# A graph layer's input transposed by DMA instead of on TensorE, and the first passes' loads and splits reordered

## The chip, the cores and the metric

The kernel runs on one core of a Trainium2 chip. The metric is the device time of one execution in microseconds (us). The engines are TensorE (PE: matmuls and transposes), VectorE (DVE), ScalarE (ACT), GpSimd (POOL) and SyncE (SP), which issues all DMAs of this kernel. Each engine runs its own list of instructions in order and waits on semaphores.

## What is computed

The input x is 128 graphs of 64 nodes with 384 features. Two layers follow, each behind a layer norm and a relu, each with a residual:

```python
h = jnp.maximum(_layernorm(x, axis=-1), 0.0)
x = x + _L0_gnn_ref(h, adj, ...)   # 12 heads: q, k, v; masked softmax(q k' + beta adj); probs @ v
h = jnp.maximum(_layernorm(x, axis=-1), 0.0)
x = x + _L1_gnn_ref(h, adj, ...)   # two rounds (E, F):
...
u = jnp.einsum('bid,bjd->bij', h, h) / temper
a = jax.nn.softmax(u, axis=-1)
delta = a * adjacency_matrix
attn = delta / (jnp.sum(delta, axis=-1, keepdims=True) + 1e-10)
ctx = (attn * upper) @ hl + diag_a * hs + (attn * lower) @ hr
o = (ctx - mean) / jnp.sqrt(var + LN_EPS) * g + beta
return relu(o)
```

hl, hs and hr are h times three weight matrices (plus biases).

## The kernel before

The rows are cut into U = 32 units of UN = 256 rows: T = 2 tiles of 128 rows, 4 graphs. Every product is made from halves: a value is written as an fp16 "hi" (by ScalarE) plus an fp16 "lo", the rest (by VectorE or GpSimd), and TensorE adds three products. Weights are split once, at the start: ScalarE writes `w_hi`, VectorE `w_lo` (`split_weights`), from nine matrices that land in buffers used later for other things.

The work is a software pipeline. `body(i)` of every engine handles attention (stage A) of unit i (`u0`), round E of unit i-1 (`uE`), round F of unit i-2 (`uF`), and the output of unit i-3 (`uO`). The bodies for i = -2 to 3 and the last five are written out, the others are a hardware loop. The order in each engine is the order of the code. On TensorE a body is: `QK` (54 matmuls), `V` tile 0, `TE` (transposes of z), `V` tile 1, `TF` (transposes of c_E), `DE` 0 and 1 (L450), `S` (scores), `U` (similarity), `DE` 2 (L422), six `DF`, `DE` 3, `A` (flipped attention), `O` (probabilities times v), `DE` 4 and 5, `CF`, `CE`. `FILLS` and `BANKS` name the same order and the PSUM bank of each.

The names that matter here:

- Stage A's input: x lands in `x_ln`; VectorE takes statistics (`norm_stats("0")`), GpSimd makes `rstd` and `shift` (`inverse_root("0")`, L801 to L812), ScalarE writes hi into `h_nat` and the full value into `x_ln` (`norm_split`, L623 and L626), GpSimd the lo half (L918), and SyncE turns `h_nat` into `hT_A` with one DMA transpose (L348).
- Round E's input: after attention GpSimd adds into `x_res` (L904), VectorE takes statistics "1", GpSimd the root "1", ScalarE writes `z1` (shown as z, L613), TensorE transposes it in fp32 (L404), ScalarE applies relu and writes the hi half of `hT_E` (L633), VectorE the lo half (L955).
- Round F's input: `c_E`, with statistics and root "E", normalised by ScalarE (L613) and transposed by TensorE (L404).
- The softmax of a unit: VectorE's `score_sums` (L1033, L1039), GpSimd's `subtract_max` (L843), ScalarE's exps, GpSimd's lo half of the probabilities `p_nat` (L851), SyncE's DMA transposes to `pT`.
- `weigh_full` (L1014, VectorE) reads the D groups with the biases; `weigh_hi` (L644) and `weigh_lo` (L836, GpSimd) split them into `d_half_E` and `d_half_F`.
- `mask` (L1059, L1062) makes the additive mask of the next unit on VectorE.

SyncE's queue is also strict: a DMA whose semaphore isn't there holds back all behind it.

## Time and profile before

| | |
|---|---|
| median of 3 runs | 1276.51 us (1274.11 to 1276.84) |
| the profiled execution | 1276.22 us |
| its span, first to last instruction | 1274.4 us |
| busy: TensorE, VectorE, ScalarE, GpSimd | 1181.5, 956.1, 732.7, 967.8 us |
| mean granted TensorE clock | 0.974 of 2.4 GHz |

A view is read with care for what its times mean. "Idle before" an instruction is time in which its engine did nothing, and the name behind the arrow is what ended it. Merged rows of the timeline give the first start and the length of the whole run. Matmuls overlap, so the distance of two groups' starts is a better length than the last number of a row.

### The profile page before, as it was taken

The numbers are of one execution on the slowest core, as the hardware profiler recorded it, in microseconds if no ns is written. First come the engines' busy times: TensorE is split into PE (matmuls) and PEld (weight loads), VectorE is DVE, ScalarE is ACT, GpSimd is POOL, SyncE is SP. The second block draws the span as 40 slices with busy tenths as digits, with TensorE's granted clock in tenths as the row PEclk, the third lists the DMA queues.
The fourth block names the chain that finished last, engine by engine and source line by source line (L and its number), as shares of the span: only waits on it lengthen the run. The fifth ranks groups of instructions, "written<-read, shape, count | busy, mean of one in ns | idle before, by whom it ended". The sixth has DMA issues, their size and how long they took to land.

```text
span 1274.4 us, 45805 instructions
## 1 busy us (share of the span) xinstructions
PE 1181.5 (93%) x17024; PEld 845.6 (66%) x17024; DVE 956.1 (75%) x2116; ACT 732.7 (57%) x1662; POOL 967.8 (76%) x1207
## 2 busy tenths in 40 slices
PE   1279999999999999999999999999999999999774
PEld 1257766777777676777777767777677777776543
DVE  4546877777788777778877877788787777877753
ACT  4344565666556556665565566655656666565432
POOL 3266788888887788888777888877778888777753
PEclk9689999999999999999999999999999999999987
DMA  7655654556554455555544555645445555544311
GB/s 212 146 109 118 119 114 116 132 132 141 129 134 108 107 130 132 132 141 125 132 109 111 131 132 128 145 120 124 109 116 128 131 141 137 127 102 96 93 30 40
DMA packets 343933, 154.94 MB, mean 122 GB/s; under 512 B 290640, under 2 KB 335568, under 8 KB 343888
## 3 DMA queue, kind: packets, MB, share of 16 engines
q1 hardware_dynamic: 343888, 154.33, 52.0%
q8 instruction: 30, 0.49, 0.2%
q14 instruction: 15, 0.12, 0.0%
HBM read 52.83 MB, written 25.17 MB: 61 GB/s over the span
## 4 chain that ended last, share of the span: by engine, by line
PE 88%; DVE 3%; DMA 2%; SPq 2%; POOL 2%; issue 1%; ACT 1%; POOLq 0%; DVEq 0%; ACTq 0%
PE bank L450 30%; PE bank L422 22%; PE bank L412 14%; PE bank L503 5%; PE bank L484 5%; PE bank L525 4%; PE bank L437 3%; PE bank L404 3%; PE bank L469 1%; SPq L298 1%; DMA x_ln<-x 1%; DMA pT<-p_nat 1%; DMA hT_A<-h_nat 1%; POOL p_nat L851 0%; POOL x_res L904 0%
## 5 line engine op out<-in xcount | busy, mean ns | idle before, releaser
L1014 DVE TENSOR_TENSOR d_full<-bank,bias_rows 128x384 f32<-128x384 f32 x256 | 139.4, 554 | 101.2 <-PE bank L450 100.6
L450 PE MATMUL bank<-w_hi,hT_E 128*64 128x384 f16 x1536 | 207.3, 331 | 8.4 <-DVE c_E L1014 5.9
L450 PE MATMUL bank<-w_hi,hT_F 128*64 128x384 f16 x1536 | 200.7, 330 | 0.0
L412 PE MATMUL bank<-hT_A,w_hi 128*128 128x256 f16 x1152 | 193.4, 275 | 0.0
L412 PE MATMUL bank<-hT_A,w_lo 128*128 128x256 f16 x576 | 158.9, 276 | 25.8 <-DMA hT_A<-h_nat 25.8
L836 POOL TENSOR_TENSOR d_half_E<-d_full,d_half_E 128x384 f16<-128x384 f32 x128 | 116.0, 917 | 47.5 <-ACT d_half_E L644 47.3
L644 ACT CAST d_half_E<-d_full 128x384 f16<-128x384 f32 x128 | 64.1, 512 | 136.6 <-DVE d_full L1014 136.6
L836 POOL TENSOR_TENSOR d_half_F<-d_full,d_half_F 128x384 f16<-128x384 f32 x128 | 117.9, 942 | 22.2 <-ACT d_half_F L644 22.2
L450 PE MATMUL bank<-w_lo,hT_E 128*64 128x384 f16 x768 | 131.1, 329 | 0.0
L450 PEld LDWEIGHTS bank<-w_hi,hT_E 128*64 128x64 f16 x1536 | 94.6, 111 | 52.9 <-issue 25.1
L450 PE MATMUL bank<-w_lo,hT_F 128*64 128x384 f16 x768 | 127.2, 328 | 0.5 <-issue 0.5
L450 PEld LDWEIGHTS bank<-w_hi,hT_F 128*64 128x64 f16 x1536 | 87.5, 110 | 54.9 <-issue 20.0
L412 PEld LDWEIGHTS bank<-hT_A,w_hi 128*128 128x128 f16 x1152 | 113.9, 99 | 13.7
L689 ACT ACTIVATE p_nat<-s 128x768 f16<-128x768 f32 x64 | 53.9, 843 | 111.2 <-POOL s L843 111.0
L851 POOL TENSOR_TENSOR p_nat<-s,p_nat 128x768 f16<-128x768 f32 x64 | 104.7, 1656 | 10.3 <-ACT s L691 10.0
L871 POOL TENSOR_TENSOR x_res<-x_res,param_rows 128x768 f32<-128x768 f32 x32 | 58.2, 1818 | 68.1 <-DVE y L1074 66.7
L422 PE MATMUL bank<-w_hi,hT_F 128*128 128x384 f16 x384 | 104.7, 328 | 0.0
L422 PE MATMUL bank<-w_hi,hT_E 128*128 128x384 f16 x384 | 104.7, 328 | 0.0
L422 PE MATMUL bank<-w_hi,hT_A 128*128 128x384 f16 x384 | 103.9, 326 | 0.0
L613 ACT ACTIVATE z<-x_res,shift,rstd 128x384 f32<-128x384 f32 x64 | 41.8, 700 | 102.1 <-POOL shift L812 102.1
L843 POOL TENSOR_TENSOR s<-s,s_max 128x768 f32<-128x768 f32 x64 | 94.5, 1478 | 5.7 <-DVE s_max L1039 3.0
L412 PEld LDWEIGHTS bank<-hT_A,w_lo 128*128 128x128 f16 x576 | 56.9, 99 | 41.6 <-issue 34.9
(129 smaller groups left out, 3220.6 us busy)
## 6 DMA issues: line engine op xcount, KB each, us to landing
v_dup<-v_both SPq DMA_DIRECT2D x128, 198.0 KB, 3.8
x_ln<-x SPq DMA_DIRECT2D x32, 384.0 KB, 3.6
x_res<-x SPq DMA_DIRECT2D x32, 384.0 KB, 3.1
qx_both<-q_both SPq DMA_DIRECT2D x128, 96.0 KB, 2.3
out<-x_res SPq DMA_DIRECT2D x32, 384.0 KB, 2.5
x_old<-out SPq DMA_DIRECT2D x32, 384.0 KB, 4.9
out<-y SPq DMA_DIRECT2D x32, 384.0 KB, 4.3
adj<-adj SPq DMA_DIRECT2D x64, 64.0 KB, 2.4
```

Source lines behind the costliest of these rows:

```text
L412: last = nc.tensor.matmul(out_ap, wh[:, w, c, m * P:(m + 1) * P], h_[:, c, hh, node0:node0 + nodes], start=(n == 0), stop=(n == 3 * C - 1))
L422: last = nc.tensor.matmul(out_ap, h_[:, c, hh, t * P:(t + 1) * P], wh[:, w, c, :], start=(n == 0), stop=(n == 3 * C - 1))
L450: last = nc.tensor.matmul(out[side * N:(side + 1) * N, 0:D], h_[:, c, hh, at], wh[:, wround(r, which), c, :], start=(n == 0), stop=(n == 3 ...
L484: last = nc.tensor.matmul(ps(g, t)[own, 0:D], aT[:, ah, slot + t, own], d_half[stage_][:, t, gr, dh, :], start=(n == 0), stop=(n == 2))
L503: last = nc.tensor.matmul(dst, qx[qh][:, c * UG + graph, slot:slot + 2, :].rearrange("p h q -> p (h q)"), k_half[kh][:, c, graph * N:(grap ...
L644: nc.scalar.copy(d_half[stage_][:, t, gr, 0, :], d_full[:, of, gr, :])\
L689: nc.scalar.activation(p_nat[:, t, :, 0:4:3, :], s[:, t, :, :].rearrange("p a (g k) -> p a g k", g=G), ACT.Exp).then_inc(sem["p_hi"], 1)
L836: nc.gpsimd.tensor_tensor(d_half[stage_][:, t, gr, 1, :], d_full[:, of, gr, :], d_half[stage_][:, t, gr, 0, :], ALU.subtract)\
L843: nc.gpsimd.tensor_tensor(rows_of, rows_of, s_max[:, t, :].unsqueeze(2).to_broadcast([P, PAIRS * G, N]), ALU.subtract).then_inc(sem["s_sub ...
L851: nc.gpsimd.tensor_tensor(p_nat[:, t, :, 1:3, :], s[:, t, :, :].rearrange("p a (g k) -> p a g k", g=G), p_nat[:, t, :, 0:4:3, :], ALU.subt ...
L871: nc.gpsimd.tensor_tensor(x_res[:, :, :], x_res[:, :, :], param_rows[:, 0:1, :].to_broadcast([P, T, D]), ALU.add)\
L1014: nc.vector.tensor_tensor(dst, ps(g, 3 * t + which)[:, 0:D], bias_rows[:, r, which // 2, :], ALU.add)\
```

## The change

1. TensorE's `TE` transposes of z are gone. ScalarE (`relu_split`) writes, from x_res, the fp16 relu value into a new buffer `z_nat` and the fp32 relu value into `z1`, per tile: four activations in place of two, and the two relu activations of `hT_E` are gone. GpSimd (`first_layer_lo`) writes the lo half of `z_nat`, in place of VectorE's `relu_lo`. SyncE turns `z_nat` into `hT_E` with one DMA transpose, ahead of the q moves. `TF` moves ahead of `V` tile 1.
2. VectorE's statistics of unit i+2 move behind the score sums, the similarity maximum and `c_E`. On GpSimd the root "0" moves behind both `subtract_max`, and the lo half of the attention input is made in two places, its first tile between `weigh_lo("F")` and `weigh_lo("E", 1)`, its second last.
3. At the start SyncE loads only three weight matrices ahead of the first transpose; the other six and the biases come behind it. ScalarE normalises unit 0 before any weight split, and the splits of weights 3 to 8 go into the pass of unit 0, 6 to 8 landing in buffers of their own. The scaling of the biases on GpSimd comes one pass earlier.

```diff
-    [("QK", k) for k in range(3)] + [("V", 0), ("TE", 0), ("TE", 1), ("V", 1), ("TF", 0), ("TF", 1)]
+    [("QK", k) for k in range(3)] + [("V", 0), ("TF", 0), ("TF", 1), ("V", 1)]
...
             sp.dma_start(x_ln[:, :, :], x_rows(0)).then_inc(sem["x_in"], 16)
-            for n in range(6):
+            for n in range(3):
                 load_weight(n)
...
+                if live(uE):
+                    if live(uE - 1):
+                        sp.wait_ge(filled["DE"], nth("DE", uE - 1, 5))
+                    sp.wait_ge(sem["z_hi"], due("z_hi", uE))
+                    sp.wait_ge(sem["z_lo"], due("z_lo", uE))
+                    sp.nop(nofuse=True)
+                    sp.dma_start_transpose(hT["E"][:, :, :, :].rearrange("p c x (t n) -> p (c x t) n", t=T),
+                                           z_nat[:, :, :, :, :].rearrange("p c x t d -> p (c x t d)"))\
+                      .then_inc(sem["hE_turned"], 16)
...
+                if is_first(i + 1):
+                    for n in range(3, 9):
+                        load_weight(n)
...
-                if live(uE):
-                    pe.wait_ge(sem["z1"], due("z1", uE))
-                    transposes(i, "TE", "E", z1, uE)
...
-                    pe.wait_ge(sem["tE_lo"], due("tE_lo", uE))
+                    pe.wait_ge(sem["hE_turned"], due("hE_turned", uE))
...
+            def relu_split(u):
...
+                for t in range(T):
+                    nc.scalar.activation(z_nat[:, :, 0, t, :], x_res[:, t, :].rearrange("p (c d) -> p c d", c=C), ACT.Relu,
+                                         bias=shift["1"][:, t:t + 1], scale=rstd["1"][:, t:t + 1])\
+                        .then_inc(sem["z_hi"], 1)
+                    nc.scalar.activation(z1[:, t, :], x_res[:, t, :], ACT.Relu, bias=shift["1"][:, t:t + 1],
+                                         scale=rstd["1"][:, t:t + 1]).then_inc(sem["z_full"], 1)
...
+            def first_layer_lo(u, t):
+                pool.wait_ge(sem["z_full"], due("z_full", u, t + 1))
+                pool.wait_ge(sem["z_hi"], due("z_hi", u, t + 1))
+                if live(u - 1):
+                    pool.wait_ge(sem["hE_turned"], due("hE_turned", u - 1))
+                nc.gpsimd.tensor_tensor(z_nat[:, :, 1, t, :], z1[:, t, :].rearrange("p (c d) -> p c d", c=C),
+                                        z_nat[:, :, 0, t, :], ALU.subtract).then_inc(sem["z_lo"], 1)
```

GpSimd, one period (i = 3, written out; the loop's is the same), from the score subtractions to the residual add. mv0 are VectorE's statistics of unit i+2; `h_nat` is stage A's input. Before:

```order
L801 TENSOR_SCALAR ve<-mv 128x2 [waits mv0]
...
L812 TENSOR_TENSOR shift<-neg_mean,rstd 128x2 [waits neg_mean0,rstd0]
L836 TENSOR_TENSOR d_half_E<-d_full,d_half_E 128x384 [waits d_hiE] x2
L843 TENSOR_TENSOR s<-s,s_max 128x768 [waits s_max] x2
L851 TENSOR_TENSOR p_nat<-s,p_nat 128x6x128 [waits p_turned,exp0,p_hi] x2
...
L836 TENSOR_TENSOR d_half_F<-d_full,d_half_F 128x384 [waits d_hiF] x4
L836 TENSOR_TENSOR d_half_E<-d_full,d_half_E 128x384 [waits d_hiE]
L904 TENSOR_TENSOR x_res<-hT_full,x_res 128x384 [waits o_ready,xb]
```

After:

```order
L852 TENSOR_TENSOR d_half_E<-d_full,d_half_E 128x384 [waits d_hiE] x2
L875 TENSOR_TENSOR s<-s,s_max 128x768 [waits s_max] x2
L817 TENSOR_SCALAR ve<-mv 128x2 [waits mv0]
...
L828 TENSOR_TENSOR shift<-neg_mean,rstd 128x2 [waits neg_mean0,rstd0]
L883 TENSOR_TENSOR p_nat<-s,p_nat 128x6x128 [waits p_turned,exp0,p_hi] x2
...
L852 TENSOR_TENSOR d_half_F<-d_full,d_half_F 128x384 [waits d_hiF] x4
L861 TENSOR_TENSOR h_nat<-x_ln,h_nat 128x3x128 [waits hA_turned,hA_hi,hA_full]
L852 TENSOR_TENSOR d_half_E<-d_full,d_half_E 128x384 [waits d_hiE]
L939 TENSOR_TENSOR x_res<-hT_full,x_res 128x384 [waits o_ready,xb]
```

The root of mv0 has moved from ahead of `d_half_E` to between the subtractions and the probabilities, and one `h_nat` subtraction now stands ahead of the second `d_half_E`.

GpSimd, the end of the same period, from the root "1" to the root "E". Before:

```order
L812 TENSOR_TENSOR shift<-neg_mean,rstd 128x2 [waits neg_mean1,rstd1]
L801 TENSOR_SCALAR ve_F<-mv_F 128x2 [waits mvF]
L807 TENSOR_TENSOR rstd_F<-ve_F,half_power 128x2 [waits veF]
L918 TENSOR_TENSOR h_nat<-x_ln,h_nat 128x3x128 [waits hA_turned,hA_hi,hA_full] x2
L801 TENSOR_SCALAR ve_E<-mv_E 128x2 [waits mvE]
```

After:

```order
L828 TENSOR_TENSOR shift<-neg_mean,rstd 128x2 [waits neg_mean1,rstd1]
L869 TENSOR_TENSOR z_nat<-z,z_nat 128x3x128 [waits hE_turned,z_hi,z_full]
L817 TENSOR_SCALAR ve_F<-mv_F 128x2 [waits mvF]
L823 TENSOR_TENSOR rstd_F<-ve_F,half_power 128x2 [waits veF]
L869 TENSOR_TENSOR z_nat<-z,z_nat 128x3x128 [waits hE_turned,z_hi,z_full]
L817 TENSOR_SCALAR ve_E<-mv_E 128x2 [waits mvE]
```

Two subtractions of z stand where two of `h_nat` stood, around the root "F".

TensorE, from the end of `V` tile 0 to the first `DE` group, in a loop period. Before:

```order
L422 MATMUL bank<-w_hi,hT_A 128x384
...
L404 MATMUL bank<-ident,z 128x128 [waits c_readyE]
L404 MATMUL bank<-ident,z 128x128 x3
...
L422 MATMUL bank<-w_hi,hT_A 128x384 [waits c_readyF]
...
L404 MATMUL bank<-ident,c_E 128x128 [waits c_readyE,zE]
L404 MATMUL bank<-ident,c_E 128x128 x3
...
L450 MATMUL bank<-w_hi,hT_E 64x384 [waits q_lo]
```

After:

```order
L434 MATMUL bank<-w_hi,hT_A 128x384
L416 MATMUL bank<-ident,c_E 128x128 [waits c_readyE,zE]
L416 MATMUL bank<-ident,c_E 128x128 x3
...
L434 MATMUL bank<-w_hi,hT_A 128x384 [waits c_readyF]
...
L258 REGISTER_ALU [waits hE_turned]
L462 MATMUL bank<-w_hi,hT_E 64x384 [waits q_lo]
```

The transposes of z are gone, and those of c_E, which wait for zE, stand one `V` group earlier.

## Rows read from the trace of the kernel before

**Rows 1.** TensorE's waits in the span: sum us, times, longest us

```profile
PE bank L412 <- DMA hT_A<-h_nat: 25.8, 1, 25.8
PE bank L525 <- DMA pT<-p_nat: 22.8, 2, 21.8
PE bank L404 <- ACT c_E L613: 11.8, 2, 7.2
```

**Rows 2.** Stretch; PE, PEld, DVE, ACT, POOL busy (count); PE clock, DMA share, GB/s

```profile
246.00:600.00 354.00, 353.74 (x5212) 254.46 (x5208) 285.46 (x637) 214.52 (x486) 287.89 (x363) 1.00 0.54 127
```

**Rows 3.** TensorE's timeline in one period: start us, length us, what

```profile
625.12 0.82 PE L404 MATMUL bank<-ident,z 128*128 128x128 f32 x6
625.77 0.33 PE L422 MATMUL bank<-w_hi,hT_A 128*128 128x384 f16 x1
627.24 0.82 PE L404 MATMUL bank<-ident,c_E 128*128 128x128 f32 x6
634.51 0.34 PE L422 MATMUL bank<-w_hi,hT_E 128*128 128x384 f16 x1
```

**Rows 4.** GpSimd's timeline, same period and the next's first part

```profile
609.59 1.91 POOL L836 TENSOR_TENSOR d_half_F<-d_full,d_half_F 128x384 f16<-128x384 f32 x2 [0.33 <-ACT d_half_F L644]
612.87 0.92 POOL L836 TENSOR_TENSOR d_half_E<-d_full,d_half_E 128x384 f16<-128x384 f32 x1 [1.37 <-ACT d_half_E L644]
619.58 0.23 POOL L801 TENSOR_SCALAR ve_F<-mv_F 128x2 f32<-128x2 f32 x1 [1.30 <-DVE mv_F L948]
620.56 1.78 POOL L918 TENSOR_TENSOR h_nat<-x_ln,h_nat 128x384 f16<-128x384 f32 x2
622.31 0.22 POOL L801 TENSOR_SCALAR ve_E<-mv_E 128x2 f32<-128x2 f32 x1
623.47 0.20 POOL L812 TENSOR_TENSOR shift_E<-neg_mean_E,rstd_E 128x2 f32<-128x2 f32 x1
631.64 0.23 POOL L801 TENSOR_SCALAR ve<-mv 128x2 f32<-128x2 f32 x1 [0.17 <-DVE mv L948]
633.07 1.79 POOL L836 TENSOR_TENSOR d_half_E<-d_full,d_half_E 128x384 f16<-128x384 f32 x2
638.23 3.25 POOL L851 TENSOR_TENSOR p_nat<-s,p_nat 128x768 f16<-128x768 f32 x2 [0.33 <-ACT s L691]
```

**Rows 5.** ScalarE's timeline, the two normalisations

```profile
618.31 1.31 ACT L613 ACTIVATE z<-x_res,shift,rstd 128x384 f32<-128x384 f32 x2 [2.90 <-POOL shift L812]
623.70 1.31 ACT L613 ACTIVATE c_E<-c_E,shift_E,rstd_E 128x384 f32<-128x384 f32 x2 [0.97 <-POOL shift_E L812]
```

**Rows 6.** VectorE's timeline, the statistics of unit i+2

```profile
630.11 1.02 DVE L944 BATCH_NORM_STATS2 stats<-x_ln 128x6 f32<-128x384 f32 x2 [0.74 <-DMA x_ln<-x]
631.23 0.25 DVE L948 BATCH_NORM_AGGREGATE mv<-stats 128x2 f32<-128x6 f32 x2
```

**Rows 7.** The DMA transpose of line 348 (hT_A), all 32

```profile
DMA to landing us min/median/max: 4.0/4.4/7.4
```

**Rows 8.** GpSimd's timeline in the first pass: end of unit 0's input

```profile
11.78 0.91 POOL L918 TENSOR_TENSOR h_nat<-x_ln,h_nat 128x384 f16<-128x384 f32 x1 [0.28 <-ACT x_ln L626]
```

**Rows 9.** The chain that ended last, in order of time: start us, length us, what

```profile
10.98 0.43 SPq L298
...
18.92 6.73 DMA hT_A<-h_nat
...
47.10 1.03 DVE stats L944 x2
```

**Rows 10.** Groups by line: count, busy us, mean ns of one, idle before

```profile
L1062 DVE SCALAR_TENSOR_TENSOR madd<-adj,beta_col,madd 128x256 f32<-128x256 f32 x32 | 31.0, 968 | 1.1
L933 DVE SCALAR_TENSOR_TENSOR w_lo<-c_F,w_hi 128x384 f16<-128x384 f32 x4 | 5.0, 1274 | 0.4 <-ACT w_hi L604 0.4
L859 POOL TENSOR_SCALAR bias_rows<-bias_rows 128x1536 f32<-128x1536 f32 x1 | 4.1, 4114 | 0.1
L933 DVE SCALAR_TENSOR_TENSOR w_lo<-x_old,w_hi 128x384 f16<-128x384 f32 x4 | 2.0, 549 | 0.0
```

More of the change, by code:

```diff
@@ L198, in build @@
         late = chunks_of(*(b[:, :, :].rearrange("p t d -> p (t d)") for b in (c_s["E"], c_s["F"], x1_old, y, z1)))
-        w_landing = [early[n * C:(n + 1) * C] for n in range(3)] + 2 * [late[n * C:(n + 1) * C] for n in range(3)]
+        last = chunks_of(d_half["F"][:, :, :, :, :].rearrange("p t g x d -> p (t g x d)").bitcast(F32),
+                         hT["F"][:, :, :, :].rearrange("p c x n -> p (c x n)").bitcast(F32),
+                         d_half["E"][:, :, :, :, :].rearrange("p t g x d -> p (t g x d)").bitcast(F32))
+        w_landing = [b[n * C:(n + 1) * C] for b in (early, late, last) for n in range(3)]
         bank = [ctx.enter_context(nc.psum_tensor(f"bank{b}", [P, BANK], F32)) for b in range(8)]
@@ L334, in body @@
                           .then_inc(sem["qx_moved"], 16)
-                if is_first(i):
-                    for n in range(6, 9):
-                        sp.wait_ge(w_lo_done, C * (n - 2))
-                        load_weight(n)
                 if live(i + 2) and not is_first(i + 2):
@@ L350, in body @@
                       .then_inc(sem["hA_turned"], 16)
+                if is_first(i + 1):
+                    for n in range(3, 9):
+                        load_weight(n)
+                    for r in range(2):
+                        for half, at in ((slice(0, N), 0), (slice(N, P), 2)):
+                            sp.dma_start(bias_rows[half, r, 0, :], biases[3 * r + at, :].partition_broadcast(N))\
+                              .then_inc(bias_in, 16)
+                        sp.dma_start(bias_rows[:, r, 1, :], biases[3 * r + 1, :].partition_broadcast(P)).then_inc(bias_in, 16)
                 if live(i):
@@ L709, in body @@
                 if live(uE):
-                    norm_apply("1", uE, z1, x_res, "z1")
+                    relu_split(uE)
                 if live(u0):
@@ L739, in body @@
                 if is_first(u0):
-                    split_weights(range(6, 9))
+                    norm_split(1)
+                    split_weights(range(3, 6))
+                if is_first(uE):
+                    act.wait_ge(w_lo_done, 9 * C)
                 if live(uE):
@@ L749, in body @@
                     weigh_hi("F", uF, 0)
-                if live(i + 2):
+                if live(i + 2) and not is_first(i + 1):
                     norm_split(i + 2)
                 if is_first(i + 2):
-                    split_weights(range(2, 6))
+                    split_weights(range(3))
                     act.wait_ge(cols_scaled, 1)
+                if is_first(u0):
+                    split_weights(range(6, 9))
                 if joint_live(v):
@@ L1104, in body @@
                 if is_first(u0):
-                    split_weights(range(6, 9))
+                    split_weights(range(3, 6))
                 if joint_live(v):
@@ L1109, in body @@
                     weigh_full("DE", "E", 0, uE, 0, (2,))
+                if live(i + 2):
+                    norm_stats("0", i + 2, x_ln, "x_in")
+                if is_first(i + 2):
+                    split_weights(range(3))
+                    dve.wait_ge(const_in, 48)
+                    dve.wait_ge(cols_scaled, 1)
+                if is_first(u0):
+                    split_weights(range(6, 9))
                 if live(uF):
```

95 lines of the change are left out of this document (39 added, 56 removed).

## The prediction, made before the changed kernel ran

> **What bounds the kernel now.** I read the sum of TensorE's waits first [rows 1]: in 1274.4 us it stands still for about 80, and two waits are most of that. 25.8 us pass before its first matmul (the first transposed input, hT_A), and 21.8 us of the second row are one wait for the first softmax's transposed probabilities, pT. Then I read the table of stretches [rows 2]: between 246 and 600 us TensorE is busy 353.74 of 354.00 us at full clock. So the kernel is a gap-free TensorE loop of 36.6 us per unit (32 units, 256 rows each), with a start-up of about 100 us. In the loop a matmul taken away is worth its own time, unless a wait takes its place; VectorE, ScalarE and GpSimd matter only through how late they feed it. I therefore read one period on each engine, in one time frame, 600 to 640 us [rows 3 to 6], and count distances in it.
>
> **Loop, step 1: what goes.** The six transposes of z stand from 625.12 to the next matmul at 625.77, 0.65 us; they are exposed [rows 3]. Everything on TensorE behind them moves 0.65 us earlier in each period. ScalarE's and VectorE's relu splits of that result go too; nobody waits for these two engines here, so that alone is worth nothing.
>
> **Loop, step 2: what becomes late on GpSimd.** The statistics of unit i+2 now follow `c_E` on VectorE, and their inverse root stands between the score subtractions and the probabilities' low half. Before, the root ran at 631.64 [rows 4], out of the way. Now: the matmul group that fills c_E starts at 634.51, takes 1.57, and starts 0.65 earlier, so it ends at 635.43; c_E starts about 0.10 later, the statistics 0.47 after that (636.00) and need 1.37 to the end of both aggregations (630.11 to 631.48) [rows 6]: 637.37. The root starts 0.16 later, as before (637.53), and holds GpSimd 1.43 (631.64 to 633.07): the probabilities start at 638.96 instead of 638.23 [rows 4]. That is 0.73 later on the clock and 1.38 later against a TensorE that is 0.65 ahead. One half of the attention input's subtraction, 0.87 (half of the 1.78 row), now also stands between `d_half_F` and `d_half_E`. Against 1.38 + 0.87 = 2.25 stand the idle times that GpSimd had on this way, 0.33 and 1.37 [rows 4]: 0.55 are left over. They go straight through the residual add, the statistics of x_res and the root to shift "1".
>
> **Loop, step 3: the chain to TensorE.** From shift "1" (618.28, just ahead of z's 618.31 [rows 5]) to shift "E" (623.47 + 0.20 = 623.67 [rows 4]) GpSimd needed 5.39. Now: ScalarE's two relus of the first tile (pitch 0.60, length 0.70, starts and latencies 0.10) 1.40, low half 0.87, root F 0.98, low half 0.87, root E 1.36: 5.48. Shift "E" is 0.55 + 0.09 late, and c_E's normalisation, which ended at 625.01 [rows 5], is seen at about 625.71. Before, its consumer stood at 627.24, over 2 us away. Now the transposes of c_E take the removed ones' place at 625.12 [rows 3]. That is the new wait: **0.59 us per period**, paid against 0.65. It releases nothing else that was late.
>
> **Loop, step 4: the DMA transpose.** The low half of z ends at 618.83 + 1.40 + 0.87 + 0.98 + 0.87 = 622.95, SyncE issues at about 623.1. The existing transpose of the same shape lands 4.0 to 4.4 us after its issue in the middle (7.4 at worst, at the start) [rows 7]: 627.1 to 627.5. Its matmuls stand behind the c_E transposes and one V group: 625.71 + 0.66 + 1.46 = 627.83. It is hidden, by 0.3 to 0.7 us, and only because step 3's wait is there. In SyncE's queue it stands ahead of the four q moves, which come some 2 us later. The scores that need them stand behind two `DE` groups (3 us) after 627.83, so I take them as covered, and leave what is beyond to the range.
>
> **Loop, sum.** 28 periods (i = 2 to 29) at -0.65 + 0.59: -1.5 us. In i = 30 and 31 there are no statistics of i+2 ahead of the probabilities, so the wait nearly goes: -1.2. In i = 32 the removed transposes stood in idle time: 0.
>
> **Start-up.** The first hT_A transpose was issued at 18.92 though its input was ready at 11.78 + 0.91 = 12.69 [rows 8, 9]; the queue held 15 later loads. Now ScalarE starts with it at shift "0" and not after two weight splits, so its low half ends near 10.5 and the transpose issues at 11.1. Bounds for its landing are 4.0 and the 6.7 of rows 9; I take 5.5, nearer the start-up's own row: TensorE starts at 16.7 instead of 25.8, -9. Part is lost again at once. Eighteen weight loads and six bias loads now stand in SyncE's queue behind the transpose and ahead of the q moves, at 0.47 us each [rows 9]; I put the q moves at 27 and the scores at 32 to 33. GpSimd then has the attention input of unit 1, the bias scaling of 4.1 us [rows 10], which has moved ahead of the first softmax, and the x_res add in front of the first subtraction: 37.5. VectorE's nine weight splits still stand ahead of the statistics of unit 2, and GpSimd waits for these in its root before the probabilities. They cost 0.55 to 1.27 us each [rows 10]; at the 8 us in sum between these ends the probabilities start at 46.7 and TensorE's second start is 54 instead of 61.8: **-8**. In the next pass the score sums no longer wait for the x_ln load as at 47.10 [rows 9], but the DMA transpose comes ahead of the q moves: -2 net. Start-up: **-10**, bounds -6 (splits all at the slow row, backlog in the DMA rings) and -12 (splits at the fast one).
>
> **Total.** Profiled execution 1276.2 us (span 1274.4); -10.0 -1.5 -1.2 = 1263.5; the median of before is 0.3 above it, so **1264**.
>
> **Ports.** VectorE's splits took 1274 ns while GpSimd subtracted and 549 when it did not; the mask's second operation takes 968 ns in the loop [rows 10]. The Trainium skill (SBUF — State Buffer, section "SBUF: two separate sides") says that VectorE with two SBUF inputs and a GpSimd operation lock each other out for the whole instruction. The rows agree. This speaks against the change, which adds two SBUF-to-SBUF subtractions per period to GpSimd.
>
> **Rivals.**
> (a) The new waits are larger than what is removed: slower. The mechanism: the mask's operation, which runs beside the second pair of d_half_F (609.59 [rows 4]), now meets a back-to-back run of three GpSimd operations, that pair and the attention input's; if it loses the port to all of them it ends about 1.8 us later, and d_full, d_half_E and shift "1" with it. One d_half subtraction more (0.9) on the chain gives 0.59 + 0.9 per period: 28 x 0.84 = +24 -11 = 1289. It decides for "slower" from 0.4 us beyond step 3's 0.59. For it: the 968 ns row. Against: the split rows show one blocked instruction at a time, not a run. Chance 0.15.
> (b) No wait arises, because the root finds an earlier slot or the idle times on the way are larger than I count: 30 x 0.65 = -19.5, with the start-up 1247. For it: TensorE waited for c_E in two places only [rows 1]. Against: the slack of 2.1 us is exactly what the reordering takes away. Chance 0.13.
> (c) The start-up gives little, since the biases, weights and splits keep the first softmax where it was, and the loop gives its 0: -2, 1274, no change. For it: the same nine splits stand in front of the same statistics. Against: 15 issues leave the first transpose's way. Chance 0.12.
> Forecast (start-up -6 to -12, wait 0.3 to 0.9 us per period, 1253 to 1273): chance 0.60.
>
> **Numbers.** A measurement here tells 0.2% (2.6 us) from no change. Faster: the forecast and (b), 0.73. Same: most of (c) and the edge, 0.11. Slower: (a) and a little of (c), 0.16. The range leaves out (a) beyond a small excess and the far end of (b): 1248 to 1279.
>
> **What the profile after would show.** Step 1: no transposes of z on TensorE, no gap where they were. Steps 2 and 3: a wait of TensorE on ScalarE's c_E in every period, 0.3 to 0.9 us, about 17 us in sum, and GpSimd's root "0" idle until VectorE's mv; if there is none, (b). Step 4: no wait on hT_E beyond 2 us in sum; a large one breaks step 4. Start-up: first matmul at 15 to 18 us and attention's first at 52 to 57. If it is at 60, (c).

## The result: slower by 1.4%, and the profile after

The changed kernel takes 1293.88 us (median of four runs, 1292.24 to 1295.05); the kernel before, run beside it, 1275.7. The ratio is 1.0144, with a 95% interval of 1.0132 to 1.0157. The profiled execution has a span of 1292.4 us against 1274.4: 18.0 us more. Forecast were 1264 and a range of 1248 to 1279, so the result lies beyond the range, on the slower side.

**Where the 18 us arise.** GpSimd's bias add into `x_res` stands once in each body, so its start is a mark for every period. Before, it starts at 75.15 in i = 1, 149.87 in i = 3, 1102.00 in i = 29 and 1174.81 in i = 31; after, at 68.87, 145.85, 1118.57 and 1191.33. So the changed kernel is 6.3 us ahead in i = 1 and 4.0 in i = 3, and 16.6 behind in i = 29: the 26 periods between cost (1118.57 - 145.85 - 952.13) = 20.6 us, 0.79 each (37.41 instead of 36.62). What follows costs 1.4 more. The loop is the loss; the start-up gained about half of what was forecast.

TensorE's waits after, over the span (answers [rows 1]): engine and line, releaser, sum in us, times, longest.

```profile
PE bank L416 <- ACT c_E L620: 37.6, 31, 8.0
PE bank L537 <- DMA pT<-p_nat: 19.4, 2, 18.5
PE bank L424 <- DMA hT_A<-h_nat: 17.9, 1, 17.9
PE bank L481 <- ACT attn L683: 13.3, 29, 6.9
```

And the stretch of [rows 2] after:

```profile
246.00:600.00 354.00, 343.17 (x4898) 237.18 (x4897) 280.23 (x599) 215.11 (x482) 304.59 (x372) 1.00 0.59 134
```

TensorE is no longer busy without a gap: 10.8 of 354 us are missing, at full clock. The waits within 200 to 1150 us alone, in the same columns, show which ones repeat:

```profile
PE bank L416 <- ACT c_E L620: 20.1, 25, 0.8
PE bank L481 <- ACT attn L683: 5.6, 26, 0.2
```

The forecast one on `c_E` is there, and one that was not forecast, on `attn`, the softmax of the second layer. TensorE's timeline of one period shows them, and a third:

```profile
615.57 0.63 PE L481 MATMUL bank<-ident,attn 128*128 128x128 f32 x4 [0.22 <-ACT attn L683]
620.80 1.17 PE L496 MATMUL bank<-d_half_F,aT 128*64 128x384 f16 x12
621.80 1.44 PE L496 MATMUL bank<-d_half_E,aT 128*64 128x384 f16 x12
623.20 0.28 PE L424 MATMUL bank<-hT_A,w_lo 128*128 128x256 f16 x1
629.10 0.33 PE L434 MATMUL bank<-w_hi,hT_A 128*128 128x384 f16 x1
631.52 0.87 PE L416 MATMUL bank<-ident,c_E 128*128 128x128 f32 x6 [0.80 <-ACT c_E L620]
652.97 0.63 PE L481 MATMUL bank<-ident,attn 128*128 128x128 f32 x4 [0.22 <-ACT attn L683]
```

The transposes of z are gone, as [rows 3] had them. The transposes of c_E wait 0.80, those of attn 0.22. Context E takes 1.40 from its start to the next QK (621.80 to 623.20); before, and in every version below in which `d_half_E` is early, it takes 1.07 or 1.08. The 0.3 us is a wait inside a merged group, and no view of waits names it; the versions below point to the low half of the last `d_half_E`.

Matmuls overlap, so the idle times of these rows are too short, and the distance from start to start is the better measure. The table has such distances from TensorE's timeline, as means of the 24 or 25 full periods between 200 and 1120 us. e2, e3 and e9 are versions described below; in e9 TensorE has no gap in the loop.

| from start to start, us | before | changed | e2 | e3 | e9 |
|---|---|---|---|---|---|
| `V` tile 0 to the first `DE` group | 4.44 | 4.70 | 4.48 | 3.81 | 3.67 |
| `DE` 3 to `O` (attn's transposes between) | 2.17 | 2.42 | 2.42 | 2.42 | 2.17 |
| context E to the next `QK` | 1.08 | 1.38 | 1.07 | 1.36 | 1.08 |
| the period | 36.57 | 37.39 | 36.87 | 36.48 | 35.81 |

All other distances agree within 0.01 us. Over e9 the changed kernel has 1.02 at the c_E transposes, 0.26 at attn's and 0.31 in context E, 1.59 us in sum. The kernel before has the z transposes, 0.66, and 0.11 more: its first `DE` group starts 0.75 us behind the c_E transposes in its best periods and 0.86 in the mean, a small irregular wait. 1.59 - 0.66 - 0.11 = +0.82 us per period, which is the whole difference (37.39 - 36.57).

GpSimd's timeline of the same period and the next (answers [rows 4]):

```profile
615.90 1.98 POOL L852 TENSOR_TENSOR d_half_F<-d_full,d_half_F 128x384 f16<-128x384 f32 x2 [0.33 <-ACT d_half_F L657]
621.49 0.92 POOL L852 TENSOR_TENSOR d_half_E<-d_full,d_half_E 128x384 f16<-128x384 f32 x1
623.93 0.20 POOL L828 TENSOR_TENSOR shift<-neg_mean,rstd 128x2 f32<-128x2 f32 x1
625.72 0.92 POOL L869 TENSOR_TENSOR z_nat<-z,z_nat 128x384 f16<-128x384 f32 x1 [1.60 <-ACT z L647]
629.62 0.51 POOL L828 TENSOR_TENSOR shift_E<-neg_mean_E,rstd_E 128x2 f32<-128x2 f32 x1
643.97 0.23 POOL L817 TENSOR_SCALAR ve<-mv 128x2 f32<-128x2 f32 x1 [0.86 <-DVE mv L980]
645.40 3.25 POOL L883 TENSOR_TENSOR p_nat<-s,p_nat 128x768 f16<-128x768 f32 x2
649.42 1.81 POOL L843 TENSOR_TENSOR ea<-m_s,sides 128x768 f32<-128x768 f32 x1
```

The root "0" now waits 0.86 for VectorE's mv, and the probabilities start behind it. From c_E's bias add on VectorE (641.98) to the probabilities (645.40) it is 3.42 us. The delay of the probabilities that step 2 forecast is there, at its size. VectorE's timeline beside that:

```profile
630.52 1.80 DVE L1096 SCALAR_TENSOR_TENSOR y<-y,rstd_F,param_rows 128x384 f32<-128x384 f32 x2
641.98 0.56 DVE L1036 TENSOR_TENSOR c_E<-bank,bias_rows 128x384 f32<-128x384 f32 x1
649.90 1.35 DVE L997 SCALAR_TENSOR_TENSOR den<-esum,easum 128x4 f32<-128x4 f32 x1
```

`den` has four elements in a partition and takes 1.35 us; it ends at 651.25, within 0.02 of GpSimd's `ea` (649.42 + 1.81 = 651.23).

The start-up after, from the timelines of ScalarE, SyncE and TensorE:

```profile
6.81 1.28 ACT L630 ACT_TABLE_LOAD   x1 [6.81 <-POOL rstd L823]
12.15 2.88 SPq L352 DMA_TRANSPOSE hT_A<-h_nat  x1
17.95 0.37 PE L424 MATMUL bank<-hT_A,w_lo 128*128 128x256 f16 x1 [17.95 <-DMA hT_A<-h_nat]
55.78 2.75 PE L537 MATMUL bank<-v_dup,pT 128*64 128x33 f16 x96 [18.48 <-DMA pT<-p_nat]
71.50 0.35 PE L462 MATMUL bank<-w_hi,hT_E 128*64 128x384 f16 x2 [3.74 <-issue]
```

The first matmul is at 17.95 (25.79 before), unit 0's attention at 55.78 (61.77 before).

### The profile page after: what moved, and what is told of

It reads as the page before. It is cut to its first block and busy times, and to the rows that moved or that the text cites. A ratio compares the mean times of both kernels' runs of the same rounds, so it can differ in the third digit from the quotient of the medians.

```text
span 1292.4 us, 45528 instructions
## 1 busy us (share of the span) xinstructions
PE 1175.3 (91%) x16832; PEld 812.6 (63%) x16832; DVE 960.7 (74%) x2052; ACT 740.1 (57%) x1662; POOL 1043.6 (81%) x1271
## 5 line engine op out<-in xcount | busy, mean ns | idle before, releaser
L424 PE MATMUL bank<-hT_A,w_lo 128*128 128x256 f16 x576 | 158.2, 275 | 17.9 <-DMA hT_A<-h_nat 17.9
L462 PEld LDWEIGHTS bank<-w_hi,hT_E 128*64 128x64 f16 x1536 | 89.0, 111 | 59.4 <-issue 25.4
L644 ACT ACTIVATE z_nat<-x_res,shift,rstd 128x384 f16<-128x384 f32 x64 | 44.8, 699 | 120.3 <-POOL shift L828 120.3
L869 POOL TENSOR_TENSOR z_nat<-z,z_nat 128x384 f16<-128x384 f32 x64 | 58.6, 916 | 50.5 <-ACT z L647 50.5
```

What stands on the lines that cost most here:

```text
L424: last = nc.tensor.matmul(out_ap, wh[:, w, c, m * P:(m + 1) * P], h_[:, c, hh, node0:node0 + nodes], start=(n == 0), stop=(n == 3 * C - 1))
L462: last = nc.tensor.matmul(out[side * N:(side + 1) * N, 0:D], h_[:, c, hh, at], wh[:, wround(r, which), c, :], start=(n == 0), stop=(n == 3 ...
L644: nc.scalar.activation(z_nat[:, :, 0, t, :], x_res[:, t, :].rearrange("p (c d) -> p c d", c=C), ACT.Relu, bias=shift["1"][:, t:t + 1], sca ...
L869: nc.gpsimd.tensor_tensor(z_nat[:, :, 1, t, :], z1[:, t, :].rearrange("p (c d) -> p c d", c=C), z_nat[:, :, 0, t, :], ALU.subtract).then_i ...
```

## The experiments

Two figures are given for each version: the median with its ratio to the kernel before, run beside it on the same chip, and the period, which is the spacing of the mark above between i = 3 and i = 29, divided by 26. This period contains the first, less regular passes and so differs by up to 0.09 from that of the table above.

| version | median us | ratio to before (95%) | period |
|---|---|---|---|
| before | 1273.9 to 1275.7 | 1 | 36.62 |
| changed | 1293.9 | 1.0144 (1.0132 to 1.0157) | 37.41 |
| e1 statistics and root 0 back | 1298.1 | 1.0178 (1.0162 to 1.0195) | 37.53 |
| e2 input half back | 1277.7 | 1.0017 (1.0008 to 1.0027) | 36.86 |
| e3 c_E transposes back | 1270.9 | 0.9962 (0.9949 to 0.9974) | 36.55 |
| e4 all three back | 1281.3 | 1.0050 (1.0034 to 1.0067) | 36.96 |
| e5 start-up only | 1268.8 | 0.9952 (0.9935 to 0.9969) | 36.57 |
| e6 = e3 + den from one tile | 1268.9 | 0.9957 (0.9942 to 0.9972) | 36.56 |
| e8 = e3 + half in the gap | 1257.8 | 0.9874 (0.9854 to 0.9894) | 36.12 |
| e9 = e8 + earlier statistics | 1249.4 | 0.9811 (0.9786 to 0.9836) | 35.84 |
| e10 = e3 + ea in two halves | 1262.1 | 0.9899 (0.9878 to 0.9921) | 36.38 |
| e11 = e9 + early table load | 1249.2 | 0.9793 (0.9777 to 0.9810) | 35.83 |
| e12 = e9 + early statistics of unit 2 | 1247.0 | 0.9784 (0.9768 to 0.9801) | 35.85 |
| e13 = e11 + e12 | 1245.7 | 0.9774 (0.9757 to 0.9790) | 35.84 |

### e1: statistics and root "0" in their old places

```diff
 # VectorE, i >= 1
+norm_stats("0", i + 2, x_ln, "x_in")
 weigh_full("DE", "E", 0, uE, 0, range(2))
...
 weigh_full("DE", "E", 0, uE, 0, (2,))
-norm_stats("0", i + 2, x_ln, "x_in")
 # GpSimd, i >= 1
+inverse_root("0", i + 2)
 weigh_lo("E", uE, 0)
 subtract_max(u0, 0)
 subtract_max(u0, 1)
-inverse_root("0", i + 2)
```

> The changed kernel with one thing undone, from i = 1 on: the statistics of unit i+2 stand again ahead of d_full_E's first tile on VectorE, and their root again ahead of d_half_E's first tile on GpSimd. Theory 'order' (the loop's loss is GpSimd's order: root 0 between the score subtractions and the probabilities makes all that follows 1.38 us late against TensorE): the waits of TensorE on attention (0.22 us per period), ahead of the scores' QK of the next unit (0.33) and on c_E (0.80) go, since each is smaller than 1.38; the period falls from 37.40 to 36.0 to 36.3 us, the time to 1256 to 1266. Theory 'ports' (the two added subtractions of z with two SBUF inputs lengthen VectorE's operations beside them, wherever the root stands): most of the waits stay, 1280 to 1293. Theory 'DMA' (the added transpose delays other transfers): no change, 1293.

Measured 1298.1 us: no gain, and 4 us above the changed kernel. None of the three theories had that. TensorE's waits are the same kind (c_E up to 0.8, attn now up to 0.6). VectorE's row tells why; it is given for e4 below, where it is the same: the statistics stand 2.3 to 2.6 us waiting for the load of `x_ln`, and what follows them on VectorE, the scores included, is late by that. The probabilities start as late behind TensorE's `DE` 2 as in the changed kernel (5.13 and 5.10 us in the mean), so the run does not test what the old place is worth without that wait. Something else that the change did had made the old place too early.

### e2: the attention input's first half back at the end

```diff
 weigh_lo("F", uF, 1)
-attention_input_lo(i + 2, 0)
 weigh_lo("E", uE, 1, (0,))
...
 inverse_root("E", uE)
+attention_input_lo(i + 2, 0)
 attention_input_lo(i + 2, 1)
```

> The changed kernel with one thing undone: the first half of the attention input's low part no longer stands between d_half_F and d_half_E on GpSimd; both halves stand at the end. Theory 'order': 0.87 us leave the way to shift 1; the wait ahead of the next unit's QK (0.33) and nearly all of that on c_E (0.80) go, the one on attention (0.22) stays because it lies ahead of that place: period 36.2 to 36.5, time 1260 to 1272. Theory 'ports': the three back-to-back GpSimd operations beside the mask are one fewer, so also the mask gets shorter by some 0.2, but the waits stay above half: 1280 to 1288. Theory 'DMA': 1293.

Measured 1277.7, 6 us above the range of "order" and 2 below that of "ports". The profile shows what was overlooked. GpSimd's and TensorE's timelines of e2:

```profile
610.81 0.91 POOL L852 TENSOR_TENSOR d_half_E<-d_full,d_half_E 128x384 f16<-128x384 f32 x1 [0.31 <-ACT d_half_E L657]
623.61 0.88 PE L416 MATMUL bank<-ident,c_E 128*128 128x128 f32 x6 [0.58 <-ACT c_E L620]
```

Without the 0.87 us subtraction GpSimd waits 0.31 for ScalarE, so 0.55 are won. Of these TensorE takes 0.32 itself, because context E no longer waits (1.07 us to the next QK). 0.23 are left for c_E, and its wait falls from 0.80 to 0.58. The attn wait of 0.22 stays. A wait that lies earlier on TensorE hides part of a later one, so the two are not removed by the same microsecond.

### e3: the transposes of c_E back behind the second V group

```diff
-    ... ("V", 0), ("TF", 0), ("TF", 1), ("V", 1)]
+    ... ("V", 0), ("V", 1), ("TF", 0), ("TF", 1)]
 # TensorE
+values(i, 1)
 transposes(i, "TF", "F", c_s["E"], uF)
-values(i, 1)
```

> The changed kernel with one thing undone: TensorE's transposes of c_E stand again behind the second V group, as before the change (1.46 us of other work more ahead of them). Theory 'order': the wait on c_E (0.80 us per period) goes, the other two (0.22 and 0.33) stay; the transposed hT_E then lands just as TensorE asks for it, 0 to 0.3 us of wait on it may come in its place: period 36.6 to 36.9, time 1271 to 1280. Theory 'the chain only slips' (everything late stays late, and the next unit's waits grow by what this one lost): 1285 or more.

Measured 1270.9, at the lower edge of "order": 23 us less than the changed kernel by moving six transposes, and 0.4% faster than the kernel before. The loop has no wait on c_E left. The waits on attn and in context E stay (0.25 and 0.29 by starts), and in front of the first `DE` group small waits remain, 0.13 in the mean; one of them, 0.4 us, is on hT_E. So this one placement cost more than the whole loss: the c_E transposes had been put where those of z had been, one V group (1.46 us) ahead of their old place, and 1.0 us earlier than their input allows.

### e4: all three back

The three diffs above together.

> The changed kernel with all three undone at once: what is left of the change is z's split and its DMA transpose in place of TensorE's six transposes and the two relu splits, and the new start-up. Theory 'order': no wait of TensorE in the loop, period 36.6 - 0.65 = 35.95 us, so 28 x 1.45 = 41 us less than the changed kernel: 1250 to 1257, faster than the kernel before by 1.5 to 2%. Theory 'ports': 36.3 to 36.6 and 1262 to 1270. Theory 'DMA' (the transposed z lands too late once the c_E wait no longer covers it): a wait on hT_E of over 0.3 us per period, and over 1262.

Measured 1281.3, outside what "order" expected by 24 us. TensorE's, VectorE's and SyncE's timelines of e4:

```profile
611.02 0.63 PE L481 MATMUL bank<-ident,attn 128*128 128x128 f32 x4 [1.08 <-ACT attn L683]
618.33 0.28 PE L424 MATMUL bank<-hT_A,w_lo 128*128 128x256 f16 x1
```

```profile
632.27 1.02 DVE L977 BATCH_NORM_STATS2 stats<-x_ln 128x6 f32<-128x384 f32 x2 [2.52 <-DMA x_ln<-x]
```

```profile
623.57 1.48 SPq L328 DMA_TRANSPOSE hT_E<-z_nat  x1
625.33 2.83 SPq L340 DMA_DIRECT2D qx_both<-q_both  x4
628.49 0.41 SPq L345 DMA_DIRECT2D x_ln<-x  x1
```

The chain is this. The new transpose of z stands in SyncE's queue ahead of the q moves, and behind these stands the load of x_ln. Before the change the q moves were issued at 623.43 and x_ln at 626.54, 5.7 and 8.8 us after the QK that started at 617.75; here 7.0 and 10.2 us after the QK at 618.33. The load is 1.4 us later, and VectorE, which had waited 0.74 for it [rows 6], waits 2.52. Everything behind the statistics is late, until TensorE waits 1.08 on attn. How much of the 1.4 is the transpose's issue (1.48) and how much ScalarE's two more relus ahead of the q evictions was not separated. The "DMA" theory had the right engine and the wrong place: hT_E itself is in time, the load behind it is not.

### e5: the new start-up alone

The kernel before with `load_weight`, `split_weights`, the bias loads and the bias scaling in their new places, and nothing of z's transpose. (The diff is the one of the change, without the lines that name hE, z_nat, TE and TF.)

> The kernel before with the new start-up alone: three weights first, the other six and the biases behind the first transpose, the weight splits and the bias scaling in their new places, no statistics of unit 2 ahead of the first scores. z is transposed by TensorE as before, and from i = 1 on every engine's order is that of the kernel before. The changed kernel was 5.3 us ahead at the first scores of i = 2. Theory 'two independent parts': the same 5 us here, 1269 to 1272. Rival 'the gain needs the DMA transpose of z' (its place ahead of the q moves in the queue shifts the start-up): under 2 us, 1274 or more.

Measured 1268.8, ratio 0.9952: the start-up is worth 5 us without the DMA transpose, so the rival falls. The two parts are not wholly independent. The mark of i = 3 is at 142.59, 7.3 us ahead of the kernel before, where the changed kernel is 4.0 ahead; two periods' loop loss explains 1.6 of that, and the first `DE` group of i = 1 starts at 69.57 here and at 71.50 in the changed kernel, where it waits 3.74 us.

### e6: den from one tile

```diff
-nc.vector.scalar_tensor_tensor(den[:, span], esum[:, span], 1e-10, easum[:, span], ALU.mult, ALU.add)
+nc.vector.tensor_scalar(den[:, span], easum[:, span], 1e-10, None, ALU.add)
```

> The kernel of e3_tf_back (TensorE's transposes of c_E behind the second V group) in which den = easum + 1e-10 instead of esum * 1e-10 + easum: VectorE's operation reads one SBUF tile instead of two, and nothing else is changed (the sum of the exponentials is left out of the small term). Theory 'port lock': den took 1.35 us there only because its two SBUF inputs had to wait for GpSimd's ea of 1.81 us; now 0.1 to 0.2 us, rden is ready before ea ends, attention starts 0.1 instead of 0.3 us behind it, and TensorE's wait on attention (0.20 us per period) nearly goes: 1265 to 1268. Rival 'den waits for easum or esum, or is slow by itself': den stays at 1.35, 1271.

VectorE's timeline of e6, with `ea` of GpSimd at 601.37 for 1.81:

```profile
601.85 1.35 DVE L997 TENSOR_SCALAR den<-easum 128x4 f32<-128x4 f32 x1
```

den still takes 1.35 and ends with ea. The ratio is that of e3 within the intervals. So two inputs are not the condition here. Either such an operation is held with one input too, or den waits for something else; e10 tells these apart.

### e10: GpSimd's ea as two operations

```diff
-nc.gpsimd.tensor_tensor(ea[:, span, :, :], m_s ..., sides ..., ALU.mult).then_inc(sem["ea"], 1)
+for part in range(span.start // T, span.stop // T):
+    last = nc.gpsimd.tensor_tensor(ea[:, T * part:T * (part + 1), :, :], m_s ..., sides ..., ALU.mult)
+last.then_inc(sem["ea"], 1)
```

> The kernel of e3_tf_back with GpSimd's ea (1.81 us) issued as two operations of half the size, with the same result. VectorE's den (four elements a partition) took 1.35 us there, with one SBUF input as with two, and ended when ea ended. Theory 'VectorE is held for the whole GpSimd instruction that it meets': den now ends with the first half, 0.4 to 0.5 us long, rden is ready before ea ends, attention starts about 0.1 instead of 0.3 us behind ea, and TensorE's wait on it (0.20 us per period) nearly goes, less the cost of one more GpSimd operation (0.1): 1266 to 1269. Rival 'den waits for data, or shares the port element by element': den keeps 1.35, and the time is 1271 to 1274.

VectorE's and GpSimd's timelines of e10:

```profile
598.46 0.54 DVE L999 SCALAR_TENSOR_TENSOR den<-esum,easum 128x4 f32<-128x4 f32 x1
```

```profile
597.98 1.96 POOL L843 TENSOR_TENSOR ea<-m_s,sides 128x384 f32<-128x384 f32 x2
599.89 3.81 POOL L854 TENSOR_TENSOR d_half_F<-d_full,d_half_F 128x384 f16<-128x384 f32 x4
```

den ends at 599.00, at the end of the first half (597.98 + 0.98 = 598.96), and not with ea's data. So it is held by the GpSimd instruction that it meets, for the whole of it, and not by its own input. The view lists no wait on attn in the loop any more, but by starts half of it stays: from `DE` 3 to attn's transposes it is 1.73 us, in e3 1.86, without a wait 1.58. The time is 4 to 7 us below what was expected. A part of that is seen: the `d_full_F` behind den on VectorE is early too, and the four `d_half_F` follow each other without the 0.33 us of idle that they have in all other versions [rows 4]. The period is 0.17 lower than e3's, 4.4 us in 26 periods. By the marks another 2.2 lie ahead of i = 3 and 1.8 behind i = 29; what makes these was not looked for. An added instruction on the busiest helper engine made the kernel faster.

### e8 and e9: a version that uses GpSimd's new gap

```diff
 # e8: e3, and on GpSimd
-attention_input_lo(i + 2, 0)
 weigh_lo("E", uE, 1, (0,))
...
 inverse_root("1", u0)
+attention_input_lo(i + 2, 0)
 first_layer_lo(u0, 0)
 # e9: and on VectorE
+norm_stats("0", i + 2, x_ln, "x_in")
 weigh_full("DE", "E", 0, uE, 0, (2,))
-norm_stats("0", i + 2, x_ln, "x_in")
```

> The kernel of e3_tf_back with the attention input's first half subtraction moved from ahead of d_half_E into GpSimd's idle 1.60 us behind shift 1, where it waits for ScalarE's z. Theory 'order': 0.87 leaves the way to the last d_half_E, the hidden wait of TensorE between contexts F and E (0.30 us per period: 2.37 instead of 2.07 from the start of context F to the next QK) goes, the one on attention (0.20) stays: period 36.34 to 36.05, time 1261 to 1264. Rival 'ports': the subtraction now runs beside VectorE's c_F and c_E (one more SBUF input each) and lengthens these: 1266 to 1271.

> e8_gap, and on VectorE the statistics of unit i+2 stand ahead of c_E's bias add instead of behind it. Theory 'order': the mv that GpSimd's root 0 waits for comes about 0.5 us earlier, the idle 0.36 ahead of the root goes, so does TensorE's wait on attention (0.20): period 35.95, time 1256 to 1260. Rival (x_ln lands too late for the earlier place, as in e4_all_back where VectorE stood 2.5 us for it): VectorE waits again, 1264 or more.

Measured 1257.8 and 1249.4, 3 and 7 us below what was expected. In e8 context E takes 1.08 us again and little more than the attn wait is left (0.26 by starts). In e9 the stretch of [rows 2] reads

```profile
246.00:600.00 354.00, 354.00 (x5226) 248.28 (x5223) 291.59 (x620) 223.06 (x504) 318.54 (x385) 1.00 0.62 141
```

TensorE has no gap at all, with GpSimd at 318.54 of 354 us. The period is 35.84, 0.78 less than before: the 0.66 of the transposes and, by the table of starts, 0.11 of the small wait that the kernel before has behind its c_E transposes. e9's periods are 35.80 or 35.81 each, those of the kernel before 36.46 to 36.77. e9 has the DMA transpose, the changed kernel's place of the statistics behind the scores, and its start-up; it beats the kernel before by 1.9%. Against e5, which has the start-up alone, it is 19 us faster (1249.4 and 1268.8, from one chip): that is what the DMA transpose with this order is worth once nothing waits. How much of it the order alone would give without the transpose was not run.

### e11, e12, e13: the start-up

```diff
 # e11, ScalarE, ahead of the first body
+act.wait_ge(pool_const, 1)
+nc.scalar.activation(u_nmax[:, 0:T], half_power[:, :], ACT.Relu)
 # e12, VectorE, i = 0 only
+norm_stats("0", i + 2, x_ln, "x_in")
 split_weights(range(3, 6))
 similarity_max(v)
-norm_stats("0", i + 2, x_ln, "x_in")
```

> The kernel of e9_gap_stats with one added operation of ScalarE ahead of all others (a relu of two elements a partition, into a tile that is rewritten later), so that its table load of 1.28 us does not stand between shift 0 and the first split of the input. Theory 'the first transpose's input bounds the first matmul': it comes 1.3 us earlier (16.7 instead of 17.9), but the second start of TensorE is set by the splits behind the q moves, which stand in a queue of loads: 0.5 to 1.3 us of it arrive at the end, 1248 to 1249 against e9's 1249.4. Rival 'the weights bound it' (their third load is waited for 0.83 us by ScalarE): no change of the first matmul beyond 0.3.

> The kernel of e9_gap_stats with, in the first pass only, the statistics of unit 2 ahead of VectorE's splits of weights 3 to 5 instead of behind them. Theory (the prediction's start-up step): GpSimd's root 0, and the probabilities behind it, wait there 4.7 us for these splits; now the root follows the second score subtraction at once, the probabilities start at 44.1 instead of 48.7, and attention's first matmul comes 4 to 4.6 us earlier: 1245 to 1246 against e9's 1249.4. Rival 'the splits are late next' (w_lo or the bias scaling bound the second pass instead): under 1.5 us, 1248 or more.

> e11_table and e12_stats2_first together, the best version if both do what they say: 1244 to 1245, 2.3% below the kernel before. If the two are not independent, because x_ln of unit 2 lands at 38.4 and bounds the statistics, it gives what e12 gives alone.

SyncE's row of e11:

```profile
11.05 3.97 SPq L352 DMA_TRANSPOSE hT_A<-h_nat  x1
```

The input is ready 1 us earlier, the transpose starts to be issued 1 us earlier, and its issue lasts 3.97 instead of 2.82 (e9, from 12.02) or 2.88 (changed kernel, from 12.15): it ends at 15.0, 14.8 and 15.0, and the first matmul is at 17.91, 17.82 and 17.95. e13 repeats it: from 11.17, 3.97 long, first matmul at 18.04. The eleven other versions with this start-up, which issue at 11.9 to 12.2, have issues of 1.96 to 3.28 and a first matmul at 17.42 to 18.28, so two runs at 17.9 and 18.0 show no gain. The rival's outcome came, by another mechanism: the input's readiness doesn't bound the first matmul, but neither do the weight splits, which end at 15.8 in e9 and 16.0 in e11, 2 us ahead of it. That the issue waits for the loads already queued is the likely reason; no row shows it. 1249.2 is e9's time.

TensorE's row of e12:

```profile
51.51 2.75 PE L537 MATMUL bank<-v_dup,pT 128*64 128x33 f16 x96 [14.09 <-DMA pT<-p_nat]
```

Unit 0's attention is at 51.51 instead of e9's 56.02, 4.5 us earlier as expected, and the mark is still 4.2 us ahead in i = 31 (1141.74 against 1145.95). In medians e12 is 2.4 below e9 and 2.2 below e11, less than the profile has; e12's runs spread over 1242.8 to 1248.6, the profiled one is the fastest of them, and the intervals of the ratios overlap. e13 gives 1245.7, within that spread of e12. Its ratio of 0.9774 is the lowest, but e11, e12 and e13 can't be ranked by these runs.

## Why the prediction was wrong

**What bounds the kernel: right for the kernel before.** TensorE's gap-free loop is the bound there. In the changed kernel a chain through all engines sets the period. From TensorE's `DE` 2 over c_E, the statistics, the root "0", the probabilities and the roots "1" and "E" to the c_E transposes it takes 28.61 us, and TensorE's work from these to the next `DE` 2 takes 8.78 (means as in the table of starts): together 37.39, the period.

**Step 1 (0.65 saved per period): right.** The z transposes left no gap, and by starts they were 0.66.

**Step 2 (probabilities 1.38 later against TensorE): right up to the probabilities, wrong in what it took off.** They start 3.72 us behind `DE` 2 before (634.51 to 638.23) and 5.10 after (640.30 to 645.40): 1.38 later, as forecast. From 1.38 + 0.87 = 2.25 the prediction then took off the idle times of 0.33 and 1.37, and had **0.55** left at shift "1". The 1.37 is gone in the changed kernel. The 0.33 is not: it still stands ahead of the second pair of `d_half_F`, at 615.90. What ends it is ScalarE's split of that D group, which follows attn on ScalarE's list, and attn is late with the probabilities. These rows are before and after:

```profile
609.02 0.91 ACT L644 CAST d_half_F<-d_full 128x384 f16<-128x384 f32 x2
```

```profile
615.33 0.91 ACT L657 CAST d_half_F<-d_full 128x384 f16<-128x384 f32 x2
```

Each starts 0.09 us ahead of attn's end (609.11 and 615.42). So this idle time moved with the delay and was no slack. Shift "1" ends 9.54 us behind `DE` 3 in the kernel before and 10.42 in the changed one (means): 0.88 late and not 0.55. **This is the step that failed first.**

**Step 3 (wait of 0.59 on c_E): right in kind, wrong in size.** Its chain from shift "1" to shift "E", forecast as **5.48** us, takes 6.00 (624.13 to 630.13). ScalarE started z 0.21 instead of 0.03 behind shift "1", and `shift_E` took 0.51 instead of 0.20, beside VectorE's y. So c_E's normalisation ends 1.50 us late (17.76 behind `DE` 3, before 16.26), where 0.55 + 0.09 = 0.64 were forecast.

TensorE pays these 1.50, and the 0.04 that c_E had come too late for the new place already, at three places: 0.26 at attn, 0.31 in context E and 0.97 at c_E (by starts: 629.10 + 1.46 = 630.56 would have been the start, 631.52 was), 1.54 against **0.59**. "It releases nothing else that was late" missed the first two. ScalarE's attn and TensorE's use of it, in the kernel before and (the last row) attn in the changed one:

```profile
607.83 1.28 ACT L670 ACTIVATE attn<-ea,rden 128x128 f32<-128x128 f32 x4 [0.16 <-issue]
610.41 0.66 PE L469 MATMUL bank<-ident,attn 128*128 128x128 f32 x4
```

```profile
651.55 1.28 ACT L683 ACTIVATE attn<-ea,rden 128x128 f32<-128x128 f32 x4 [2.12 <-POOL ea L843]
```

Before, attn was done at 609.11 and used at 610.41, 1.30 later. A use that waits follows 0.14 behind attn's end (652.83 to 652.97), so the slack was 1.16, less than the forecast delay of 1.38. That there would be a wait on attn could have been worked out ahead.

The three waits are one lateness and not three losses. From the probabilities to shift "E" no idle time of GpSimd is ended by TensorE, and c_E's normalisation comes at the same time behind `DE` 3 with the wait on c_E (17.76) and without it (17.75 in e3). What attn and context E had not taken, c_E would have. e2 fits: there shift "1" is 0.53 earlier (9.89 behind `DE` 3), and the three waits together are 0.53 shorter. This is argued from these rows; no run removed the wait on attn alone. Only where the wait on c_E is gone, in e3, are the other two losses of their own.

That makes 28 x (1.54 - 0.59) = 27 us of the 30 by which the forecast was missed. The start-up gave some 5 less, and the small wait of the kernel before, which no longer shows, gave 3 back. e3 shows the rest: the wait on c_E could be had for nothing by leaving the c_E transposes where they were. (In the prediction's loop sum, 28 x (0.59 - 0.65) is -1.7 and not -1.5, which changes little.)

**Step 4 (DMA transpose hidden): right for hT_E, wrong for the queue.** hT_E lands 3.7 to 4.6 us after its issue starts and makes no wait in the loop of the changed kernel. What stands behind it in the queue was taken as covered, and so it is, but only because the statistics had been moved too: e1 and e4 show 2.3 to 2.6 us of VectorE waiting for x_ln in the old order. That the move of the statistics was needed for the transpose was not seen ahead; it was priced as pure loss.

**Start-up (-10): half of it.** First matmul at 17.95 for 16.7; attention at 55.78 for 54; and in the next pass hT_E is issued at 66.67 and TensorE waits 3.74 us until 71.50, where "-2 net" was forecast. Mark of i = 3: -4.0. e5 gives -5.1 for this part alone. The first transpose was issued at 12.15 and not at 11.1, behind a table load of ScalarE (1.28 us) that the sum did not have, but e11 shows that an earlier issue gains nothing; what sets the landing stays open. GpSimd waits 5.14 us for the statistics behind VectorE's splits (4.67 in e9). The prediction had seen them ("VectorE's nine weight splits still stand ahead of the statistics"), and e12's profile shows attention 4.5 us earlier without them, its median 2.4.

**Rivals.** (a), "larger waits than what is removed", gives 1289 and is the nearest to 1293.9. Its outcome came, but its mechanism did not: the mask's second operation takes 1.21 us for 1.02 before, and not 1.8 more. Operations that were not named are longer beside the other engine (den and y on VectorE, `shift_E` on GpSimd). Of these the 0.31 of `shift_E` lie on the chain to c_E; no run tested them alone. e10 shows that without den's hold TensorE would wait half as long for attn; but den ended with ea before the change too, so the hold is what could be removed, and not what the change brought. (b) and (c) fell.

**The range.** The bounds for the wait, 0.3 to 0.9, did not reach the 1.54 that came. They had no room for an idle time that is no slack, nor for a chain of short operations that run slower beside the other engines' work.

## What to carry to other kernels

- Idle time is slack only if what ends it stays where it is. The 0.33 us ahead of `d_half_F` ended with work that was itself late, and it cost the forecast a third of a microsecond per period.
- When work is moved ahead on an engine that others wait for, list every consumer of that engine's later results with its slack in the trace (result ready to result used), and not only the one that the moved work was said to touch. Here the slack of attn, 1.16 us, stood in the trace, against a forecast delay of 1.38. Then ask whether such a wait comes on top of a later one or out of it.
- A freed slot on the bounding engine is not a place for the next work by itself: put each group behind the latest other work that its input allows. Moving one group back was worth 23 us, more than the transposes that the change removed.
- A DMA inserted into a single queue is priced by what stands behind it and when that is read, not by its own landing.

## What the runs showed of the hardware

`den`, a VectorE operation on four elements in a partition, lasts until the GpSimd instruction that it meets is over: 1.35 us beside an `ea` of 1.81, and 0.54 when `ea` is cut in two. It happened with two SBUF inputs and with one (e6). The mask's first operation, which has one SBUF input too, took 0.28 us in the kernel before and 1.03 in e10, where it starts as the second of the four `d_half_F` does (599.89 + 0.95) and ends with it. Before and e10:

```profile
610.44 0.28 DVE L1059 TENSOR_SCALAR madd<-adj 128x256 f32<-128x256 f32 x1
```

```profile
600.81 1.03 DVE L1083 TENSOR_SCALAR madd<-adj 128x256 f32<-128x256 f32 x1
```

The Trainium skill (SBUF — State Buffer, section "SBUF: two separate sides") names both conditions for this exclusive lock, two SBUF inputs or a two-port mode. "VectorE: DVE Perf Modes" of the Trainium skill (section "Mode 2×_2P") has such a mode for a tensor_scalar with its one source and its result in SBUF, in fp32 too. The runs agree; no row shows the mode in which an operation ran. VectorE's pair of y takes 1.14 us in the kernel before, 1.80 with one GpSimd subtraction beside it (e3), and this in a row with two (e2 and e4; e4's timeline):

```profile
625.02 2.48 POOL L861 TENSOR_TENSOR h_nat<-x_ln,h_nat 128x384 f16<-128x384 f32 x2
```

```profile
625.45 2.46 DVE L1097 SCALAR_TENSOR_TENSOR y<-y,rstd_F,param_rows 128x384 f32<-128x384 f32 x2
```

Both engines pay: GpSimd's two need 2.48 instead of 1.78 [rows 4].

SyncE's issue of a DMA transpose is not a fixed cost: 1.48 us in e4's loop, 2.82 to 3.97 in the start-up of e9, e11 and the changed kernel. The Trainium skill (Perfetto Trace Analysis, section "DMA Instruction — HWDGE (DVE, Sync)") says that an issue's time in the profile includes the wait for the lock of the descriptor generator and the generation of the descriptors. No row here shows which of these grew.

ScalarE's table load takes 1.28 us, ahead of its first operation. Before the change it stood at 0.80 us, in ScalarE's wait for the first weights (until 6.44), and after it at 6.81, between the root and the first split of the input; e11 took it away from there, and that was worth nothing.
